# Expert stage of a two-layer block: affinities' load, tanh and norm statistics moved to other steps of the chunk

**Profile.** One profiled execution on the slowest core, in us unless ns is written; L12 is line 12 of the kernel. 1 busy time (PEld: TensorE's weight loads), 2 busy tenths in 40 slices (PEclk: granted clock), 3 DMA queues, 4 the chain that ended last, 5 costly groups with the idle time before them and its releaser, 6 DMA issues. The chain is left out here.

```text
span 1231.5 us, 28405 instructions
## 1 busy us (share of the span) xinstructions
PE 1187.9 (96%) x9635; PEld 956.9 (78%) x9635; DVE 1077.8 (88%) x2101; ACT 928.4 (75%) x1601; POOL 719.5 (58%) x801
## 2 busy tenths in 40 slices
PE   8999999999999999999999999999999999899997
PEld 6888887777877777777777777777777788799976
DVE  6999998997978989889889888888798897889996
ACT  5899998888777776777776777767777777777762
POOL 4667677865545735755646547457455333477773
PEclk9999999999999999999999999999999999999999
DMA  6411111107897898898888878878988989111004
GB/s 151 105 36 30 34 30 32 35 14 183 191 217 184 201 224 194 199 227 195 205 208 202 211 191 206 224 183 197 219 200 208 215 190 207 40 32 32 23 2 137
DMA packets 120711, 178.92 MB, mean 145 GB/s; under 512 B 22160, under 2 KB 83160, under 8 KB 120600
## 3 DMA queue, kind: packets, MB, share of 16 engines
q1 hardware_dynamic: 110688, 171.43, 57.7%
q10 hardware_dynamic: 9912, 6.10, 1.8%
HBM read 161.75 MB, written 15.73 MB: 144 GB/s over the span
## 5 line engine op out<-in xcount | busy, mean ns | idle before, releaser
L1432 ACT CAST e_mh<-e_m 128x1024 fp32r<-128x1024 f32 x256 | 267.4, 1044 | 69.9 <-DVE e_m L1350 68.4
L1350 DVE TENSOR_TENSOR e_m<-shared,raw 128x1024 f32<-128x1024 f32 x171 | 207.7, 1214 | 64.3 <-ACT shared L1424 37.2
L1234 POOL TENSOR_TENSOR e_ml<-e_m,e_mh 128x1024 fp32r<-128x1024 f32 x80 | 198.3, 2479 | 103.0 <-ACT e_mh L1432 101.5
L1361 DVE TENSOR_TENSOR e_ml<-e_m,e_mh 128x1024 fp32r<-128x1024 f32 x176 | 235.4, 1338 | 1.9 <-ACT e_mh L1432 1.5
L1424 ACT ACTIVATE shared<-shared 128x1024 f32<-128x1024 f32 x171 | 172.1, 1007 | 67.0 <-PE shared L1475 57.3
L1504 PE MATMUL e_py<-e_mh,wdh 128*128 128x512 f32 x512 | 203.1, 397 | 3.2 <-DVE held L1309 3.2
L1505 PE MATMUL e_py<-e_mh,wdl 128*128 128x512 f32 x512 | 202.6, 396 | 0.0
L1508 PE MATMUL e_py<-e_ml,wdh 128*128 128x512 f32 x512 | 165.8, 405 | 16.0 <-DVE e_ml L1361 13.3
L1473 PE MATMUL shared<-r_xh,wuh 128*128 128x512 f32 x348 | 137.7, 396 | 0.1
L1475 PE MATMUL shared<-r_xl,wuh 128*128 128x512 f32 x348 | 137.5, 395 | 0.0
L1474 PE MATMUL shared<-r_xh,wul 128*128 128x512 f32 x348 | 137.5, 395 | 0.0
(11 more groups left out here) (276 smaller groups left out, 2781.6 us busy)
## 6 DMA issues: line engine op xcount, KB each, us to landing
raw<-gates_scratch SPq DMA_DIRECT2D x512, 256.0 KB, 6.0
x_res<-in_x_dram SPq DMA_DIRECT2D x64, 64.0 KB, 1.8
xcT<-in_ctxT_dram SPq DMA_DIRECT2D x64, 64.0 KB, 2.0
held<-in_ctx_dram SPq DMA_DIRECT2D x32, 128.0 KB, 2.1
y_scratch<-held SPq DMA_DIRECT2D x60, 64.0 KB
raw<-y_scratch SPq DMA_DIRECT2D x15, 256.0 KB, 9.9
x_scratch<-held SPq DMA_DIRECT2D x56, 64.0 KB
raw<-x_scratch SPq DMA_DIRECT2D x14, 256.0 KB, 7.6
```

The costliest lines, as they stand in the source:

```text
L1234: nc.gpsimd.tensor_tensor(flat(ml[k][:]), flat(m[k][:]), flat(mh[k][:]).bitcast(F32), ALU.subtract).then_inc(m_low[1], 1)
L1350: nc.vector.tensor_tensor(flat(m[r % 3][:]), flat(pu[r % 3]), flat(gt[i % SPREAD]), ALU.mult).then_inc(gated, 1)
L1361: nc.vector.tensor_tensor(flat(ml[k][:]), flat(m[k][:]), flat(mh[k][:]).bitcast(F32), ALU.subtract).then_inc(m_low[0], 1)
L1432: nc.scalar.copy(flat(mh[k][:]), flat(m[k][:])).then_inc(m_high, 1)
```

**Old kernel.**

| | us |
|---|---|
| median of 3 runs (lowest to highest) | 1232.77 (1232.37 to 1237.66) |
| the profiled execution's own time | 1233.29 |
| its span | 1231.5 |
| PE busy | 1187.9 (96%) |
| DVE busy | 1077.8 (88%) |
| ACT busy | 928.4 (75%) |
| POOL busy | 719.5 (58%) |

**Task.**

```python
def _L0_ffn_ref(x, centroids, expert_biases, Ws_up, Ws_down, W_up, W_down):
    TOP_K = 8                        # x: 128*64 tokens of 128 words, E = 64 experts, F = 64
    shared = jax.nn.silu(xf @ Ws_up) @ Ws_down
    aff = xf @ centroids.T
    biased = aff + expert_biases
    _, idx = jax.lax.top_k(biased, TOP_K)
    sel = jnp.take_along_axis(aff, idx, axis=1)
    w = jax.nn.sigmoid(sel)
    w = w / (jnp.sum(w, axis=-1, keepdims=True) + 1e-08)
    cw = jnp.zeros((T, E), dtype=x.dtype).at[jnp.arange(T)[:, None], idx].add(w)
    h = jax.nn.silu(jnp.einsum('td,edf->etf', xf, W_up))
    y = jnp.einsum('etf,efd->etd', h, W_down)
    routed = jnp.einsum('etd,te->td', y, cw)
    return (shared + routed).reshape(B, S, D)
...
x = x + _L0_xattn_ref(_layernorm(x), ctx_1024, ctx_1024, ...)
x = x + _L0_ffn_ref(_layernorm(x), ...)
x = x + _L1_xattn_ref(_layernorm(x), ctx_1024, ctx_1024, ...)
x = x + _L1_ffn_ref(_layernorm(x), ...)
```

**Modification.** Four things move; no operation is added or taken away. In a chunk after the first, SyncE issues the two loads of the affinities ahead of the two gate loads of step 5 and no longer behind them. ScalarE's tanh of the affinities goes from the end of step 4 to step 5, between its silu and the rounding of step 4's product. The squares and fourth powers that follow go one step later, to 6 and 7. In every chunk VectorE's statistics and their aggregation for the chunk three ahead go from steps 8 and 9 to steps 5 and 6.

```diff
@@ SyncE
                     wait_apart(sp, gated, c * FULL + (i + 1 - SPREAD), idle["sp"])
-                    routing.spread_gates(sp, (r // GROUPS) % 3, i)
                     if i == 5 and c > 0 and exists(c + 1):
                         routing.load_affinities(sp, c + 1)
+                    routing.spread_gates(sp, (r // GROUPS) % 3, i)
@@ VectorE
                     if exists(c + 3):
-                        if i == 8:
+                        if i == 5:
                             stats_of(c + 3)
-                        if i == 9:
+                        if i == 6:
                             aggregate(c + 3)
@@ ScalarE
                             nc.scalar.activation(flat(pu[k]), flat(pu[k]), ACT.Silu).then_inc(silued, 1)
+                    if i == 5 and not first and live(n, 0, turns) and exists(c + 1):
+                        routing.tanh_of(act, c + 1)
                     if live(n, 1, turns) and ((r - 1) % GROUPS != FULL or ahead(chunk(1))):
...
-                    if not first and i == 4:
-                        routing.tanh_of(act, c + 1)
...
-                    if i == (4 if first else 5):
+                    if i == (4 if first else 6):
                         routing.squares(act, c + 1)
-                    if i == (5 if first else 6):
+                    if i == (5 if first else 7):
                         routing.fourth_powers_on(act, c + 1)
```

**Estimate beforehand.** TensorE's direct wait for VectorE's low part (12.4 us) was taken to bound the return at some 14 us. The aggregation's 5 us over 15 chunks gave 1232.8 - 5 = 1228; predicted 1227.5 us, 8 in 10 between 1216 and 1238.

**After the run.** Run time went up by 0.91%.

| | before | after |
|---|---|---|
| median of 12 runs, us | 1231.67 | 1245.51 |
| ratio, with its 95% interval | 1 | 1.0091 (1.0066 to 1.0116) |
| the profiled execution's own time, us | 1233.29 | 1242.11 |
| its span, us | 1231.5 | 1240.3 |
| DVE busy, us | 1077.8 | 1075.3 |

Two of the changed kernel's 12 executions were disturbed (2927.8 and 5627.1 us); they count in its median but not in the ratio. The change makes the kernel slower by 0.9%, some 11 us. The work is the same to within 3 us on each engine; what has grown is waiting.

The account below looks back on a forecast made before the run.

Parts of the forecast that it names:

- steps 7 to 9 would hold at the landing of their gates: Expert stage: VectorE's gates, waited for 34.9 us in 36 waits, come from a crowded DMA queue the change does not shorten.
- steps 5 and 6 come up to 2 us earlier: Expert stage, each chunk: with ScalarE's affinity wait gone, these two steps start up to 2 us sooner; little reaches the end.
- strongest other side: DMA engines idle just ahead of the crowded steps, gate loads 5 to 9 land about 1 us later: about 1243 us.
- a slowdown of over 0.5%: Whole kernel: the outcome slower by over 0.5%, chance 0.15, against 0.41 for faster and 0.44 for within 0.5%.
- the later issue of the gates of step 5: SyncE's queue: these gates issued 1.16 us later behind the two loads, later still where the affinities' store has not landed.
- ScalarE's wait: ScalarE's wait for the affinities, 29.4 us in 14 waits, 2.1 us a chunk: nearly all goes, little reaches the end.
- The aggregation out of step 9: VectorE, behind a multiply TensorE waits for: moving its 0.37 us returns 0.3 to 0.4 us a chunk, about 5 us.

**Why the prediction was wrong.**

**The main cause.** The change is slower by 0.9% because SyncE now issues the load of the affinities (two transfers of 64 KB) ahead of the two 256 KB gate loads of step 5. With that move alone the kernel took 1245.48 us beside 1233.33 (ratio 1.0110, 1.0067 to 1.0152); with it undone and all else kept, 1232.76 (0.9985, 0.9965 to 1.0004). How the move costs time is read from the traces. Where small transfers are served with few gate loads beside them, the DMA engines are busy only 29 to 30% (75 to 94 GB/s, against 236 among gates). Before, there was one such hollow in a chunk, 4 to 7 us behind the transpose of the sums; now there are three, from 2 to 4, 8 to 10 and 12 to 13 us. The DMA engines' share over the 23 us behind that transpose fell from 0.887 to 0.845, about 1.0 us a chunk. The gates of step 9 land at 23.09 us in place of 22.13, and VectorE's multiplies of steps 7 to 9, which wait for their gates, start 1.0 to 1.1 us later. Of that 0.72 us a chunk stays, 10 us over 14 chunks. That the move costs the time is shown by the runs; that it does so through the idle DMA engines is argued from their share and these landings, which went with the time in all eight kernels measured.

**Where the prediction failed.** It held that the DMA queue was crowded, that the change did not shorten it, and that therefore steps 7 to 9 would hold at the landing of their gates. That they are held by their gates was right. That their landing would stay was the step that failed: the gates of steps 7, 8 and 9 land 1.1, 1.1 and 1.0 us later, with the same number of bytes in the queue. The sum of the forecast had no term for this; it put it at nothing, and 1245.5 us lies above its range of 1216 to 1238. It also had steps 5 and 6 come up to 2 us earlier. In the changed kernel step 5 starts at 9.35 us behind the transpose in place of 9.38 and step 6 at 12.58 in place of 12.07, since the gates of step 5 now land at 9.22 us in place of 5.91. The prediction named the loss as its strongest other side ("leaves the DMA engines idle just ahead of the crowded steps", every gate load from 5 to 9 about 1 us later, 1243 us), and for steps 6 to 9 that came (1.0 to 1.2 us later), while step 5's gates came 3.3 us later. The forecast gave a slowdown of over 0.5% the smallest chance, 0.15.

**The part of that other side that was wrong.** It leaned on the later issue of the gates of step 5, made worse by the store that had not landed. Neither costs anything by itself. A wait for that store put ahead of the gates, with the load left behind them, held the queue for 14.2 us in 12 waits and cost nothing (ratio 1.0000, 0.9985 to 1.0015). With the load ahead but reading other data, so that nothing was waited for, the loss was there in full (1.0139, 1.0118 to 1.0160). And when the stores of rows of step 5 were put ahead of the gates as well, so that these gates went out 1.7 us later still, the kernel took 1234.72 us beside 1232.41 (1.0016, 0.9993 to 1.0039). In that kernel the gates of step 5 land as late as in the changed one, 9.20 us behind the transpose against 9.22, but step 9 starts at 22.45 against 23.21. So the late gates of step 5 are not what costs; the loss goes with the late gates of steps 7 to 9.

**ScalarE's wait.** ScalarE waited 29.4 us for the affinities; this was forecast to go and to return little. In the changed kernel it left the list of waits. With the tanh and the statistics moved and the load in its old place, the wait fell to 5.8 us, step 5 starts at 7.80 us in place of 9.38, step 9 at 22.53 in place of 22.25, and the time does not change beyond its interval.

**The aggregation out of step 9.** VectorE's aggregation of the norm statistics (0.37 us) was moved out of step 9. This was the whole of the forecast gain, 0.3 to 0.4 us a chunk and 5 us in all, and it is the second step that failed. With the statistics alone moved the kernel took 1233.19 us beside 1233.33 (1.0004, 0.9983 to 1.0025). The piece did leave its place, as step 10 follows step 9 after 3.15 us in place of 3.37; but that is 0.22 us, not 0.3 to 0.4, and of it only 0.13 us is left at step 10 in the profiled execution, where step 9 started 0.09 us later at its gates. The interval leaves room for a gain of at most about 2 us, so not for the 5 forecast.

**Small transfers, and the order in the queue.** The Trainium skill, "DMA: Bandwidth & Descriptors", section "Rules for kernel authors", tells to coalesce many small transfers, since under 64 KB mostly overhead is paid. The small transfers here are 64 KB each, just at that size, and this trace agrees in kind: 92 GB/s where they are served, 236 GB/s among gate loads of 256 KB. The Trainium skill, same page, section "Queues, rings and completion order", states that each DMA engine takes descriptors in the order of the ring. By that rule gates behind a small load are served behind it, which fits the gates of step 5: they are issued 2.1 us later than before and land 3.3 us later (9.22 us in place of 5.91).

**What stays open.** Why the small transfers use so little of the engines was not taken apart. Two possible limits, SyncE's issue of one in about 0.58 us (64 KB in 0.58 us is 113 GB/s) and the size of the packets, were not varied, but the traces speak against both as the whole reason. In the kernel with the load alone ahead, the hollow between 637.5 and 639.5 us lies behind these issues:

```profile
632.60 1.20 SPq L870 DMA_DIRECT2D x_scratch<-held  x2
...
635.08 1.16 SPq L886 DMA_DIRECT2D y_scratch<-held  x2
636.29 3.12 SPq L1078 DMA_DIRECT2D raw<-gates_scratch  x2
```

The small transfers had all been issued by 636.3 us, so the pace of their issues does not explain that hollow. And its 251 packets took 28.6% of 16 engines' 2 us, some 36 ns each (an estimate from these numbers): most of the time the engines stood idle between packets. Not known either is why four small transfers ahead of gates 5 and two behind are slow when two ahead and four behind are not. The runs changed only the place of the load and of the stores of step 5, so a rule of grouping is not shown. Nor is it known whether the load of other rows really costs more than that of the affinities (1.0139 against 1.0110 with overlapping intervals).

**What to carry to other kernels.**

In a queue that is nearly full, ask of a reordering not only what is issued later but what the DMA engines have to serve meanwhile: each stretch in which only small transfers are served is DMA time lost to the large ones behind. When the wait of one engine vanishes, look for what sets the next steps; here the landing of the gates took over at once. Such a loss shows in the DMA share by stretches and in the landings of the loads, counted from a fixed point of the chunk. The total of the waits for gates does not show it (71.1 us with no loss, 80.4 with 0.16%, 92.3 with 0.9%).

**What was not expected of the hardware.**

- Two 64 KB loads moved by one place in a queue, past two loads of 256 KB, cost 1.1% of the kernel's time and about 1.0 us of DMA time in each chunk (share 0.887 to 0.846 of 23 us), though the bytes and the number of issues are the same.
- Waiting with the queue for up to 3.8 us at the same place cost nothing (1234.40 us beside 1233.33, ratio 1.0000, 0.9985 to 1.0015).
- Two gate loads are issued in 1.14 us when the queue is free and took 2.79 us in one place of the changed kernel's queue (632.94 us) and 3.08 us in one of the kernel before (632.05 us), with no wait for a semaphore between them: the issue of a DMA can itself be held up.
